# Routing weights of three expert stages applied to the gated hidden units through a selector product, with accumulation in PSUM

### What does this kernel compute?

```python
# layer 0 (layer 3: sigmoid scores with a bias on the choice)
scores = softmax(x @ gate_w.T)
topk_w, topk_idx = top_k(scores, 2);  topk_w = topk_w / sum(topk_w)
y_all = einsum('eti,eih->eth', silu(x @ w1[e]) * (x @ w3[e]), w2)
y = sum(y_all[topk_idx, tok] * topk_w[..., None], axis=1)
shared = silu(x @ sw1) * (x @ sw3) @ sw2
x = x + y + shared
# layer 1: 32 experts, the 4 best of 8 groups, then 8 experts; weights * 2.5
down = (silu(xs @ w_gate[e]) * (xs @ w_up[e])) @ w_down[e]
routed = (down[unsort].reshape(T, K, H) * tkw[..., None]).sum(axis=1)
```

### What was edited?

- In F0, F1 and F3 the routing weights of all experts are written as high and low parts into one tile WTS (2 x 32 columns; ones for the shared units). TensorE transposes it once for each stage, ScalarE copies it to WT (64 rows x 256 tokens), and for each block one fp32r product of WT with a constant 0/1 selector (SEL8 or a column of SEL32, spread over 128 columns) puts every hidden unit's weight in bank B4. It takes the place of the WGX copies and of two transposes in each block of F0 and F3; in F1 it is new.
- `weigh(i)` multiplies SiLU by these weights, and `mul(i)` multiplies the result by the up product and writes to the free half of the up product's bank in PSUM (AV is gone). In F1 the weighted hidden units make the per-block additions to X unnecessary: F1 now accumulates its down products in bank B5 and adds once.
- LAG is 2, not 3, and AHEAD so 5, not 4. `low(i)` follows `mul(i)` at once on VectorE, and on ScalarE the split of weights stands between `silu(i)` and `hidden_high(i)`.
- The parts of the routing are done by VectorE after blocks 0 and 1, not spread over the blocks; TensorE turns the weights after `gate_up(3)`.
- The splits of three weight blocks of F1 and of F3 are done ahead of the attention before (ScalarE: ahead of A1 and of A2; GpSimd: at the start of A1 and after A2), and left out in the first three blocks of F1 and F3.

```diff
 RAW, RING = 4, 8
-LAG = 3
+LAG = 2
 AHEAD = RING - LAG - 1
+HALF_E = 32
+GRAIN = 16
+TURN_AT = 3
 FIRST_SPLIT = 6
+EARLY = RING - AHEAD
 
 LIN_N = {"gate0": 8, "wc": 256, "router1": 32, "wq": 256, "wkv": 512, "wout": 256, "gate3": 8}
 LIN_K = {k: 1 if k == "wkv" else KD for k in LIN_N}
@@ -172,10 +176,10 @@
...
         SIL = sb("SIL", [P, 3, T])
-        AV = sb("AV", [P, 3, T])
         AH = sb("AH", [P, 3, T], F32R)
         AL = sb("AL", [P, 3, T], F32R)
-        WGX = sb("WGX", [P, NT, HPAD])
+        SQ = sb("SQ", [P, 2, T])
+        WT = sb("WT", [2 * HALF_E, T], F32R)
+        sb("UNUSED", [P, 10 * BANK - 12 * T])
...
         def routed_at(f, i):
 
-            return max(0, i - 2) + (NB8 - 2 if f is F3 else 0)
+            return max(0, i - 2) + {F0: 0, F1: NB8 - 2, F2: 0, F3: NB8 + NB32 - 4}[f]
+
+        def routed(f):
+            return f in (F0, F1, F3)
+
+        def down_bank(f, t):
+            return B[5][:, bass.ts(t, D)] if f is F1 else B[6 + t][:, 0:D]
+
+        def hidden(n):
+            return B[2 + n % 2][:, T:2 * T]
...
-            def weight_columns_shared(attention):
-                pool.wait_ge(S.o, attention.unit + UNITS)
-                nc.gpsimd.memset(WGX[:, :, 2 * P:SHARED], 1.0)
-                nc.gpsimd.memset(WGX[:, :, HIDDEN:], 1.0).then_inc(S.wgx_shared, 1)
+            def whose_hidden():
+
+                for half in range(2):
+                    rows = slice(half * HALF_E, (half + 1) * HALF_E)
+                    const(nc.gpsimd.memset(WHOSE[rows], 1.0))
+                    const(nc.gpsimd.affine_select(out=WHOSE[rows], in_=WHOSE[rows], compare_op=ALU.is_ge, fill=0.0, base=0,
+                                                  pattern=[[1, HPAD // GRAIN]], channel_multiplier=-EI // GRAIN))
+                    const(nc.gpsimd.affine_select(out=WHOSE[rows], in_=WHOSE[rows], compare_op=ALU.is_ge, fill=0.0,
+                                                  base=EI // GRAIN - 1, pattern=[[-1, HPAD // GRAIN]], channel_multiplier=EI // GRAIN))
+                    const(nc.gpsimd.memset(SEL32[rows].bitcast(F32), 0.0))
+                    const(nc.gpsimd.affine_select(out=SEL32[rows], in_=SEL32[rows].bitcast(F32), compare_op=ALU.not_equal, fill=1.0,
+                                                  base=0, pattern=[[-1, HALF_E]], channel_multiplier=1))
+                nc.gpsimd.tensor_copy(SEL8[:].rearrange("p (c g) -> p c g", g=GRAIN),
+                                      WHOSE[:].unsqueeze(2).to_broadcast([2 * HALF_E, HPAD // GRAIN, GRAIN])).then_inc(S.sel, 1)
+
+            def shared_weights(turned):
+                ge(pool, S.wtt, turned)
+                const(nc.gpsimd.memset(WTS[:].bitcast(F32), 0.0))
+                nc.gpsimd.memset(WTS[:, :, 0:2].bitcast(F32), 1.0).then_inc(S.wts, 1)
...
+            def early(f):
+                for i in range(EARLY):
+                    split_low(f.w + AHEAD + i)
+
             def experts(f):
                 for i in range(f.n):
                     ahead = f.w + i + AHEAD
-                    if FIRST_SPLIT <= ahead < NW:
+                    if FIRST_SPLIT <= ahead < NW and not (f is not F0 and i < EARLY):
                         split_low(ahead)
...
-            weight_columns_shared(ATT["A0"])
+            shared_weights(0)
             for t in range(NT):
                 root(1, t)
+            whose_hidden()
...
+            early(F1)
...
+            early(F3)
+            shared_weights(2)
...
                 def hidden_high(i):
                     n = f.step + i
-                    if f in (F0, F3) and i >= 2:
-                        act.wait_ge(S.av, routed_at(f, i) + 1)
-                    else:
-                        act.wait_ge(S.mul, n + 1)
+                    act.wait_ge(S.mul, n + 1)
                     if f is F2:
                         ge(act, S.ss, i - 1)
-                        nc.scalar.activation(SQ[:, i % 2], AV[:, n % 3], ACT.Square).then_inc(S.sq, 1)
+                        nc.scalar.activation(SQ[:, i % 2], hidden(n), ACT.Square).then_inc(S.sq, 1)
                     ge(act, S.dn, n - 2)
-                    nc.scalar.copy(AH[:, n % 3], AV[:, n % 3]).then_inc(S.ah, 1)
-
-                parted = 2 if f in (F0, F3) else 1
+                    nc.scalar.copy(AH[:, n % 3], hidden(n)).then_inc(S.ah, 1)
+
+                def token_weights():
+                    act.wait_ge(S.wtt, f.route + 1)
+                    nc.scalar.copy(WT[:], B[4][0:2 * HALF_E, 0:T]).then_inc(S.wtk, 1)
+
                 for i in range(f.n):
                     silu(i)
-                    if i >= parted:
-                        hidden_high(i - parted)
-                    if f is not F2 and FIRST_SPLIT <= f.w + i + AHEAD < NW:
+                    if routed(f) and i == 2:
+                        token_weights()
+                    if routed(f) and FIRST_SPLIT <= f.w + i + AHEAD < NW and not (f is not F0 and i < EARLY):
                         split_high(f.w + i + AHEAD)
+                    hidden_high(i)
                     if f is F0 and i == KEYS1_AT:
                         keys("A1", B[5])
                     for stage, c in quant_stages(f, i):
                         quant(stage, c)
                     if f is F1:
                         own_keys(i - KEYS2_AT)
-                for i in range(f.n - parted, f.n):
-                    hidden_high(i)
+
+            def early(f):
+                for i in range(EARLY):
+                    split_high(f.w + AHEAD + i)
...
+            early(F1)
             attention(ATT["A1"], UNITS)
...
             high("wq")
+            early(F3)
             attention(ATT["A2"])
...
                     total = share(r1, 8)
-                    nc.vector.tensor_tensor(WGT[:, :, 0:8], r1, total, ALU.mult).then_inc(S.wgt, 1)
-                if 2 <= part < 6:
-                    weight_columns(f, part - 2)
-
-            def weight_columns(f, pair):
-
-                if pair == 0:
-                    dve.wait_ge(S.wgt, f.route + 1)
-                    dve.wait_ge(S.wgx_shared, 1 if f is F0 else 2)
-                cols = bass.ds(SHARED + 2 * pair * EI, 2 * EI)
-                for t in range(NT):
-                    last = nc.vector.tensor_copy(WGX[:, t, cols].rearrange("p (e i) -> p e i", i=EI),
-                                                 WGT[:, t, 2 * pair:2 * pair + 2].unsqueeze(2).to_broadcast([P, 2, EI]))
-                last.then_inc(S.wgx, 1)
+                    link(nc.vector.tensor_tensor(r1, r1, total, ALU.mult))
+                    dve.wait_ge(S.wts, 1 if soft else 2)
+                    weights_in_two(r1, 2, 8)
+
+            def weights_in_two(v, at, n):
+
+                high, low = WTS[:, :, at:at + n], WTS[:, :, HALF_E + at:HALF_E + at + n]
+                link(nc.vector.tensor_copy(high, v))
+                nc.vector.tensor_tensor(low, v, high.bitcast(F32), ALU.subtract).then_inc(S.wgt, 1)
...
-                    nc.vector.tensor_scalar(WGT[:], chances, ROUTED_SCALE, None, ALU.mult).then_inc(S.wgt, 1)
+                    link(nc.vector.tensor_scalar(chances, chances, ROUTED_SCALE, None, ALU.mult))
+                    dve.wait_ge(S.wtt, 1)
+                    weights_in_two(chances, 0, 32)
...
             def experts(f, to_stats=None):
+                def weigh(i):
+
+                    n = f.step + i
+                    dve.wait_ge(S.sil, n + 1)
+                    dve.wait_ge(S.wb, routed_at(f, i) + 1)
+                    nc.vector.tensor_tensor(SIL[:, n % 3], B[4][:, 0:T], SIL[:, n % 3], ALU.mult).then_inc(S.sw, 1)
+
                 def mul(i):
                     n = f.step + i
+                    if routed(f) and i >= 2:
+                        weigh(i)
+                        dve.wait_ge(S.sw, routed_at(f, i) + 1)
+                    else:
+                        dve.wait_ge(S.sil, n + 1)
                     dve.wait_ge(S.gu, n + 1)
-                    dve.wait_ge(S.sil, n + 1)
-                    ge(dve, S.al, n - 2)
-                    nc.vector.tensor_tensor(AV[:, n % 3], B[2 + n % 2][:, 0:T], SIL[:, n % 3], ALU.mult).then_inc(S.mul, 1)
-
-                def weigh(i):
-
-                    n = f.step + i
-                    dve.wait_ge(S.mul, n + 1)
-                    dve.wait_ge(S.wb, routed_at(f, i) + 1)
-                    nc.vector.tensor_tensor(AV[:, n % 3], B[4][:, 0:T], AV[:, n % 3], ALU.mult).then_inc(S.av, 1)
+                    ge(dve, S.al, n - 1)
+                    nc.vector.tensor_tensor(hidden(n), B[2 + n % 2][:, 0:T], SIL[:, n % 3], ALU.mult).then_inc(S.mul, 1)
 
                 def low(i):
                     n = f.step + i
                     dve.wait_ge(S.ah, n + 1)
                     ge(dve, S.dn, n - 2)
-                    nc.vector.tensor_tensor(AL[:, n % 3], AV[:, n % 3], AH[:, n % 3].bitcast(F32), ALU.subtract).then_inc(S.al, 1)
-
-                def add(i):
-
-                    n = f.step + i
-                    dve.wait_ge(S.dn, n + 1)
```

(112 more changed lines are left out.)

### What did one profiled run look like?

How to read it: one execution, slowest core, us unless ns; L and a number is a source line. 1 busy time by engine, 2 the same in 40 slices (tenths; PEclk the granted TensorE clock), 3 DMA queues, 4 the chain that set the end, 5 groups by cost and what they waited for, 6 DMA issues and landing times.

```text
span 381.4 us, 6257 instructions; the slowest of 8 cores (378.3 to 381.4 us)
## 1 busy us (share of the span) xinstructions
PE 332.2 (87%) x2053; PEld 260.4 (68%) x2059; DVE 260.4 (68%) x602; ACT 207.2 (54%) x425; POOL 174.2 (46%) x166
## 2 busy tenths in 40 slices
PE   6898878699599986799997997899899999996896
PEld 4536777687333276699997985687798533385895
DVE  4557669956866449978999997682545853258544
ACT  3791547551778444477884651886262544352541
POOL 4298217386244317479997791152102000044740
PEclk9998989999889998999998999999899999988999
DMA  6526034551011004434667362110000000004200
GB/s 162 168 84 201 23 82 125 153 150 44 27 55 56 2 0 125 125 114 136 170 173 223 110 191 77 30 29 0 0 2 1 3 0 0 0 18 148 84 3 28
DMA packets 12113, 29.78 MB, mean 78 GB/s; under 512 B 1840, under 2 KB 2480, under 8 KB 11952
## 3 DMA queue, kind: packets, MB, share of 16 engines
q1 hardware_dynamic: 12080, 29.37, 26.5%
HBM read 29.10 MB, written 0.26 MB: 77 GB/s over the span
## 4 chain that ended last, share of the span: by engine, by line
PE 59%; DVE 22%; ACT 9%; issue 7%; DMA 1%; POOL 1%; DVEq 0%; SPq 0%; ACTq 0%
PE B L1224 10%; PE B L1304 10%; PE B L1306 5%; PE B L1111 4%; PE B L1118 4%; PE B L1113 4%; PE B L1112 3%; PE B L1209 3%; DVE AL L1011 3%; PE B L1200 2%; PE B L1187 2%; PE B L1301 2%; PE B L1316 2%; DVE X L1023 1%; DVE WL L985 1%
## 5 line engine op out<-in xcount | busy, mean ns | idle before, releaser
L454 POOL TENSOR_TENSOR WL<-WS,WH 128x768 fp32r<-128x768 f32 x60 | 114.2, 1921 | 67.8 <-ACT WH L546 67.7
L1304 PE MATMUL B<-XT,WH 128*128 128x256 f32 x496 | 104.8, 295 | 6.3 <-DVE AV L998 6.2
L1304 PEld LDWEIGHTS B<-XT,WH 128*128 128x128 f32 x496 | 85.0, 200 | 7.8 <-issue 6.5
L1306 PE MATMUL B<-XT,WL 128*128 128x256 f32 x248 | 67.3, 291 | 0.0
L1011 DVE TENSOR_TENSOR AL<-AV,AH 128x256 fp32r<-128x256 f32 x70 | 50.0, 715 | 4.8 <-ACT AH L685 4.1
L546 ACT CAST WH<-WS 128x768 fp32r<-128x768 f32 x62 | 51.9, 837 | 0.0
L1224 PE MATMUL B<-EX,VU_A 128*34 128x128 f32 (+2 forms) x144 | 50.9, 465 | 0.4 <-ACT EX L617 0.3
L998 DVE TENSOR_TENSOR AV<-B,SIL 128x256 f32<-128x256 f32 x70 | 29.2, 418 | 32.1 <-PE B L1304 21.6
L1306 PEld LDWEIGHTS B<-XT,WL 128*128 128x128 f32 x248 | 49.7, 200 | 0.1
L673 ACT ACTIVATE SIL<-B 128x256 f32<-128x256 f32 x70 | 26.9, 386 | 40.0 <-PE B L1304 36.8
L956 DVE TENSOR_REDUCE QX<-B 128x4 fp32r<-128x512 f32 x48 | 31.6, 687 | 20.7 <-PE B L1200 20.3
(11 more groups left out here) (191 smaller groups left out, 609.0 us busy)
## 6 DMA issues: line engine op xcount, KB each, us to landing
WS<-wb SPq DMA_DIRECT2D x62, 384.0 KB, 3.5
QA<-qw SPq DMA_DIRECT2D x12, 256.0 KB, 3.3
LWRAW<-lw SPq DMA_DIRECT2D x1, 1072.0 KB, 11.2
X<-x SPq DMA_DIRECT2D x2, 128.0 KB, 3.2
out<-X SPq DMA_DIRECT2D x2, 128.0 KB, 1.8
BC<-bias_c SPq DMA_DIRECT2D x1, 128.0 KB, 12.4
CTX<-ctx SPq DMA_DIRECT2D x1, 64.0 KB, 4.2
BR<-bias_r SPq DMA_DIRECT2D x1, 16.0 KB, 12.4
```

The source lines that it names most:

```text
L454: nc.gpsimd.tensor_tensor(WL[:, idx % RING], WS[:, idx % RAW], WH[:, idx % RING].bitcast(F32), ALU.subtract).then_inc(S.wlo, 1)
L1304: last = nc.tensor.matmul(bank[:, 0:T], WH[:, k, at], x, start=first, stop=final)
L1306: nc.tensor.matmul(bank[:, 0:T], WL[:, k, at], x, start=False, stop=False)
```

### How long did it take before?

| | |
|---|---|
| median of 2 runs | 388.95 us (383.37 and 394.53) |
| profiled execution, its own time | 383.22 us |
| its span, slowest core (core 2) | 381.4 us; the eight cores 378.3 to 381.4 us |
| granted TensorE clock, mean by core | 0.954 to 0.969 of full speed |
| busy share of the span | PE 87%, PEld 68%, VectorE 68%, ScalarE 54%, GpSimd 46% |
| chain of work that ended last | PE 59%, DVE 22%, ACT 9%, issue 7% |

### What was predicted before the run?

TensorE was taken to set the pace in F1's steady part, with VectorE's load weighing at its end. From 383.4 us, F1 minus 5, F3 minus 3, F0 minus 2 and attention plus 1 gave 374 us, 80% between 363 and 385.

### What happened to the run time?

The edit cost 3.5% of the run time.

The changed kernel took 398.07 us (median of 11 runs) against 384.92 us (10 runs of the kernel before), a ratio of 1.0349 with a 95% interval of 1.0308 to 1.039: slower by 3.5%. The profiled execution took 396.36 us, its slowest core 394.7 us, at granted clocks of 0.957 to 0.983, no lower than before.

The account below looks back on a forecast made before the run.

Parts of the forecast that it names:

- even with the transposes that they replace: In F0 and F3, one selector product per block was taken to cost the same as the two transposes it replaces.
- The price of the selector: In F1, 32 added selector products on TensorE at 0.117 us each were to cost 3.7 us.
- The end of F1 gains 5 us as the additions go: Last part of F1: VectorE, relieved of two additions to X per block, falls below TensorE's 2.2 us; gain 5 us.
- The start of F1 gains 4 us: Start of F1: routing comes together and GpSimd, its splits done ahead, leaves VectorE alone; gain 4 us.
- F3 minus 3 us: In F3, TensorE's 3.25 us wait for WGX mostly goes, with copies gone and routing undisturbed; 3 us off.
- F0 minus 2 us: F0 starts like F3 but has nothing split ahead; 2 us off, an estimate from F3.
- The early splits cost the attention 1 us: At the attention's start, the early splits on ScalarE and GpSimd were to cost about 1 us.
- The way named for a slower time: VectorE waits for ScalarE within each block: 0.3 us over 62 blocks, 19 us, ending at 393 us; slower by over 2%: 0.11.

### Why was the prediction wrong?

The forecast was 374 us (363 to 385), faster; the kernel took 398.07 us, slower by 3.5%. The main cause of the slowdown is one term of the sum: the 32 selector products of F1 were priced like any product, at 0.117 us, 3.7 us in all, and those of F0 and F3 at nothing, as even with the transposes that they replace. That term is only half of the 24 us between forecast and result. With the selector filled up to 128 rows the kernel took 385.38 us, level with the kernel before and still 11 us over the forecast: there F1 was 6.4 us over what was forecast for it, F0 4.1 and the attention A1 4.1, and F3 4.4 under it.

- **The price of the selector (mis-sized, and decisive).** The product contracts over 64 rows and stands between products of 128 rows. In the changed kernel it starts 0.21 us behind its predecessor, the next product 0.31 us behind it, and the one after 0.22 us later, 0.74 us for three steps that otherwise take 0.35: about 0.5 us for each selector, not 0.117. With it F1's blocks were 2.63 us apart, though TensorE was never idle and VectorE was busy for 15.8 of 33 us. Three runs settle it. With zeros added so that the selector has 128 rows, F1 fell from 107.8 to 98.4 us, the kernel from 398.07 to 385.38 us. A spare product of 64 rows in 32 blocks of the old kernel, which nothing waits for, made that kernel 3.0% slower (396.48 us, F1 109.0 us); the same product with 128 rows cost nothing measurable (385.94 us, F1 98.2 us). And with the selector issued twice, the second product of 64 rows right behind the first costs 0.12 us. So it is the going over and back that costs, 0.39 us each time, not the work.
- The Trainium skill, page "TensorEngine Tiling (Array Packing)", section "Key Properties", states that "Changing tiling mode (not just tile) drains the TensorE"; its section "Available Configurations" lists 64 rows as another mode than 128. The trace agrees with that rule: the weight load of the 128-row selector starts 0.11 us before its product, beside the product that runs, while those of the 64-row one and of the product behind it start together with their products. The trace shows the overlap lost, not the draining itself.
- **"The end of F1 gains 5 us as the additions go" (wrong).** In that part of the kernel before, 240 matmuls took 34 us with VectorE busy for 33.9 us, and I took its load for the limit. With the selector on 128 rows the additions were gone, and the last 14 of F1's 34 blocks still took 35.5 us against 32.3 before (slowest cores, by the starts of the low parts), of which the selectors explain 14 x 0.117 = 1.6. One stretch of quantisation work interrupts the row of blocks in both, with two blocks 5.3 and 3.8 us behind their predecessors before, and one 5.4 with the 128-row selector. Before, the blocks then came 1.4 to 2.1 us apart and caught up; now 2.2 to 2.5. The quantisation work costs TensorE one long wait in both kernels, here the kernel before first and the one with 128 rows second:

```profile
207.70 0.55 PE L1304 MATMUL B<-XT,WH 128*128 128x256 f32 x1 [2.55 <-DVE AV L998]
215.16 0.39 PE L1349 MATMUL B<-WT,SEL 128*128 128x256 f32 x1 [2.17 <-DVE SIL L1040]
223.00:239.00 16.00, 15.97 (x131) 15.58 (x131) 8.88 (x21) 9.14 (x19) 13.20 (x11) 1.00 0.60 174
```

- VectorE ends it, but with its product behind three quantisation instructions, 3.9 us in a row before and 3.7 after, which the change leaves in place; in the ten microseconds around it the granted clock was 0.83 in both. Behind it (last line, 128 rows) 131 matmuls fill 16 us at full clock with VectorE busy for 8.9, so TensorE itself is the limit there. Freeing some 36 us of VectorE's time over the kernel (260.4 to 224.8 us) therefore brought no time. What the lower clock costs beside the wait was not isolated.
- **"The start of F1 gains 4 us" (wrong size).** The mechanism was right: with GpSimd idle, an instruction like the routing's took 0.23 us (it had been 1.90). But the routing now stands in one piece ahead of block 2, TensorE waited 2.4 us for it, and in the 10 us behind that, on the slowest core, its granted clock was 0.50, its lower level of 1.2 GHz: 39 matmuls in 10 us. Over all of F1 and all cores the time at that level hardly changed (8.9 us on average, 8.1 before), so the clock is not shown to be a loss of the change. From the start of the stage to its twentieth block the version with 128 rows took 59.9 us against 59.0 on the slowest cores, so that 1.2 us of the 4 are left beside 18 selectors' 2.1 us.
- **F3 minus 3 us (right in sum, by two errors).** Measured minus 3.6 us, with selectors of 64 rows; minus 7.4 with 128. So a selector was not even with the two transposes that it replaces, as I had put it, and the undisturbed routing was worth more than I had taken. Without the early splits and with 64 rows nothing of the gain is left (48.4 us against 48.1 before); without them and with 128 rows 4.0 us of it are (44.1).
- **F0 minus 2 us (wrong sign).** It got 1.9 us longer in the mean, between 53.0 and 57.2 us on the eight cores, where before it took 52.7 on each. Giving the selector 128 rows did not change that (54.8 us). In its timeline TensorE has a wait that the old one lacks, for the keys of the next attention, which VectorE now makes behind a block's whole line of work:

```profile
51.28 1.11 PE L1142 MATMUL B<-IDENT,KU 128*128 128x128 f32 x4 [2.79 <-DVE KU L804]
```

- Before, the same four transposes had no such wait, but just ahead of them TensorE had waited 3.29 us for the weights spread over the hidden units, and that wait is gone:

```profile
49.65 0.44 PE L1316 MATMUL B<-IDENT,WGX 128*128 128x128 f32 x2 [3.29 <-DVE WGX L862]
```

- So one wait took the place of the other, and what the change gained by dropping the spread weights it lost again at the keys. What made F0 longer than before stays open.
- **The early splits cost the attention 1 us (too little).** They cost 3.1 us of A1 in the mean, 5.2 in the version with 128 rows, and leaving them out gives it all back (45.5 us against 45.6 before). On the three cores that kept the full clock through A1 it was 1.1 us, as forecast; on the other five, with a mean clock of 0.90 to 0.93, it was 2.5 to 5.1. With the 128-row selector all eight cores had 0.87 to 0.90 and took 50.7 us. The forecast had no term for the clock; why it fell was not isolated. VectorE's instructions for the second query unit took 1.8 us each beside GpSimd's splits and 0.34 to 0.69 without. The Trainium skill, page "SBUF — State Buffer", section "SBUF: two separate sides", calls the port pair that VectorE and GpSimd share an "exclusive lock, not a bandwidth split", held for a whole instruction. The trace agrees: each of the three instructions took as long as one GpSimd split (1848 ns in the mean).
- **The way named for a slower time** was a block chained through VectorE and ScalarE and 0.3 us longer. The size came close (2.63 us instead of 2.24 between blocks with a 128-row selector), the reason did not: the selector's rows made it, and TensorE had no gap in which to wait for VectorE or ScalarE.

Summed by stage, the changed kernel's span is longer by 1.9 + 3.1 + 10.8 - 0.2 + 0.7 - 3.6 = 12.7 us, which is the difference of the mean spans, 392.4 to 379.6. Changing only the rows of the selector took back 12.7 us of the median time and 11.6 of the mean span; that the first is the same figure is chance, as its stages moved otherwise (F1 by -9.4, F3 by -3.8, A1 by +2.0 us).

### What carries over to other kernels?

Price a small matmul by its neighbours: where it uses fewer rows than they do, it breaks the overlap on both sides, here 0.39 us each time and 3% of a kernel, and padding its operands with zeros to the same rows removes that. Where TensorE's matmuls are evenly spaced and leave no gap, time freed on VectorE brought nothing here; a busy share near one beside a stretch of irregular extra work is no proof that the engine is the limit. Work moved ahead into another stage has to be priced there, by the instructions that it will run beside. And a wait that a change removes has to be followed to the next one: in F0 a wait of 3.29 us went and one of 2.79 us came in its place.

### What did the runs show of the hardware that I had not expected?

A fp32r product of 256 columns costs 0.12 us in a row of products of 128 rows and the same behind another of 64 rows, but 0.5 us alone between products of 128 rows, at full clock. The profile shows it only in part: the busy time of one rises from 0.28 to 0.38 us, the engine seems busy throughout, and the following product looks longer as well; it is the distance between starts that tells.
